# Inverse square roots by GpSimd's power, x's first rows on another queue, and an earlier pass over the down weights

## The diff under test

Four edits: the inverse roots are made by GpSimd's `pow` with exponent -0.5 and one Newton step (on VectorE for the first body, on GpSimd for the others) in the place of a bit seed and three steps; x's first rows are loaded from ScalarE's queue, and the third block of up weights takes their place on SyncE's; ScalarE's first gelu goes ahead of the high parts of the fourth block; and ScalarE's pass over the down weights goes from behind the sixth gelu to behind the third.

```diff
-            sp.dma_start(x_sb[:, 0:ROWS, :, :], x_rows[0:ROWS].rearrange("b p j d -> p b j d")).then_inc(x_loaded, 16)
+            sp.dma_start(up_sb[:, 2, :, :], up_t[:, 2, :, :]).then_inc(up_loaded[1], 16)
             sp.dma_start(up_sb[:, 3, :, :], up_t[:, 3, :, :]).then_inc(up_loaded[2], 16)
             load_rows(1)
...
+            def power(chain):
+                nc.gpsimd.tensor_scalar(ms[:, :], sumsq[:, :], 1.0 / D, EPS, ALU.mult, ALU.add).then_inc(ms_ready, 1)
+                pool_wait(ms_ready, chain + 1)
+                nc.gpsimd.tensor_tensor(rs_next[:, :], ms[:, :], exponent[:, :], ALU.pow).then_inc(power_ready, 1)
+
+            def refine(chain):
+                y, w = rs_next[:, :], newton[:, :]
+                pool_wait(power_ready, chain + 2)
+                nc.gpsimd.tensor_tensor(w, y, y, ALU.mult).then_inc(newton_step, 1)
+                pool_wait(newton_step, 4 * chain + 1)
+                nc.gpsimd.tensor_tensor(w, w, ms[:, :], ALU.mult).then_inc(newton_step, 1)
+                pool_wait(newton_step, 4 * chain + 2)
+                nc.gpsimd.tensor_scalar(w, w, -0.5, 1.5, ALU.mult, ALU.add).then_inc(newton_step, 1)
+                pool_wait(newton_step, 4 * chain + 3)
+                nc.gpsimd.tensor_tensor(y, w, y, ALU.mult).then_inc(newton_step, 1)
...
-            pool.wait_ge(rs_ready, 2)
+            nc.gpsimd.memset(exponent[:, :], -0.5).then_inc(exponent_ready, 1)
+            pool_wait(exponent_ready, 1)
+            pool_wait(sumsq_ready, TILES)
+            power(0)
+            pool_wait(rs_ready, 2)
             with pool.Fori(1, bodies) as i:
                 pool_wait(sumsq_ready, (i + 1) * TILES)
-                rsqrt(i - 1, slice(0, TILES))
-                pool_wait(newton_step, i * (1 + 4 * RSQRT_STEPS))
+                power(i)
+                refine(i - 1)
+                pool_wait(newton_step, 4 * i)
...
             def first_body():
+                gelu_half(0, 0, 0)
                 high_parts(3)
-                gelu_half(0, 0, 0)
                 gelu_half(0, 1, 0)
                 gelu_half(0, 2, 0)
+
+                act.wait_ge(down_loaded, 16)
+                nc.scalar.activation(down_round[:, :, :], down_sb[:, :, :], ACT.Abs,
+                                     accum_out=down_sum[:, :]).then_inc(down_sum_ready, 1)
                 gelu_half(0, 3, 0)
                 gelu_half(0, 0, 1)
                 next_squares(0)
                 gelu_half(0, 1, 1)
-
-                act.wait_ge(down_loaded, 16)
-                nc.scalar.activation(down_round[:, :, :], down_sb[:, :, :], ACT.Abs,
-                                     accum_out=down_sum[:, :]).then_inc(down_sum_ready, 1)
                 gelu_half(0, 2, 1)
...
                 if n == EXTRA:
-                    act.dma_start(up_sb[:, 2, :, :], up_t[:, 2, :, :]).then_inc(up_loaded[1], 16)
+                    act.dma_start(x_sb[:, 0:ROWS, :, :], x_rows[0:ROWS].rearrange("b p j d -> p b j d"))\
+                        .then_inc(x_loaded, 16)
...
             def first_rsqrt():
-                v, y, w = ms[:, :], rs_next[:, :], newton[:, :]
-                dve.wait_ge(sumsq_ready, TILES)
-                nc.vector.tensor_scalar(v, sumsq[:, :], 1.0 / D, EPS, ALU.mult, ALU.add).then_inc(ms_ready, 1)
-                dve.wait_ge(ms_ready, 1)
-                nc.vector.tensor_scalar(y.bitcast(I32), v.bitcast(I32), -0.5, RSQRT_SEED, ALU.mult, ALU.add)\
-                    .then_inc(first_rs_step, 1)
-                for n in range(RSQRT_STEPS):
-                    ...
+                y, w = rs_next[:, :], newton[:, :]
+                dve.wait_ge(power_ready, 1)
+                nc.vector.scalar_tensor_tensor(w, y, -0.5, y, ALU.mult, ALU.mult).then_inc(first_rs_step, 1)
+                dve.wait_ge(first_rs_step, 1)
+                nc.vector.tensor_tensor(w, w, ms[:, :], ALU.mult).then_inc(first_rs_step, 1)
+                dve.wait_ge(first_rs_step, 2)
+                nc.vector.scalar_tensor_tensor(rs[:, :], w, 1.5, y, ALU.add, ALU.mult).then_inc(rs_ready, 2)
```

More of the change, by code:

```diff
@@ L35 @@
 WARM_LONG, WARM_SHORT, WARM_LAST = 5, 1, 2
-RSQRT_SEED = float(0x5F3759DF)
-RSQRT_STEPS = 3
 def gated_ffn(nc, x_rows, x_cols, cond_norm_t, up_t, down_t, out_rows):
@@ L101, in gated_ffn @@
         newton = sb("newton", [P, TILES], F32)
+        exponent = sb("exponent", [P, TILES], F32)
         absmax = sb("absmax", [P, 1], F32)
@@ L171, in gated_ffn @@
         first_rs_step = sem("first_rs_step")
+        power_ready = sem("power_ready")
+        exponent_ready = sem("exponent_ready")
         rs_ready = sem("rs_ready")
```

## The computation

```python
scale = cond @ norm_w.T + 1.0
ms = jnp.mean(x * x, axis=-1, keepdims=True)
h = x * (scale[:, None, :] * jax.lax.rsqrt(ms + EPS))
u = h @ up_w.T
val, gate = jnp.split(u, 2, axis=-1)
h = val * jax.nn.gelu(gate, approximate=False)
hq = act_quant(h)            # per row: 127 / max|h|, rounded
wq = weight_quant(down_w)    # 1 / mean|down_w|, rounded to -1, 0, 1
y = hq @ wq.T
return y + x
```

## Baseline

| what | value |
|---|---|
| time, median of 3 runs | 216.58 us (216.37 to 217.17) |
| the profiled execution | 216.68 us, span 214.9 us |
| PE busy | 209.8 us, 98% of the span |
| DVE busy | 177.7 us, 83% |
| ACT busy | 144.2 us, 67% |
| POOL busy | 24.1 us, 11% |
| granted TensorE clock | full in all slices |
| TensorE's waits after 30 us | none in the list of waits |

### One profiled run, no edit

The page is one execution under the profiler, slowest core; times in us unless marked ns, Lnnn a source line. Parts: engine busy times, 40 slices in busy tenths (PEclk is TensorE's granted clock), DMA queues, the critical chain, the costliest instruction groups (busy, mean ns, idle before and its releaser), DMA issues.

```text
span 214.9 us, 4159 instructions
## 1 busy us (share of the span) xinstructions
PE 209.8 (98%) x1069; PEld 171.9 (80%) x1069; DVE 177.7 (83%) x388; ACT 144.2 (67%) x208; POOL 24.1 (11%) x122
## 2 busy tenths in 40 slices
PE   8999899999999999999999999999999999999994
PEld 4887678888788888888888888888888888888884
DVE  2549999999898958989599877979779895998884
ACT  4475899998667966369575694667753696745631
POOL 1000241001400040001400023000410005000000
PEclk9999999999999999999999999999999999999999
DMA  5975002876478532964438544695229653254564
GB/s 149 355 255 230 0 6 71 270 168 129 98 257 184 146 89 61 257 157 128 97 109 207 148 123 98 231 202 145 65 41 287 156 143 85 73 86 134 171 123 164
DMA packets 75069, 31.69 MB, mean 147 GB/s; under 512 B 64560, under 2 KB 65712, under 8 KB 74928
## 3 DMA queue, kind: packets, MB, share of 16 engines
q1 hardware_dynamic: 74336, 30.36, 52.9%
q10 hardware_dynamic: 720, 1.18, 1.6%
HBM read 19.47 MB, written 12.06 MB: 147 GB/s over the span
## 4 chain that ended last, share of the span: by engine, by line
PE 86%; DMA 4%; DVE 3%; ACT 3%; issue 1%; SPq 1%; DVEq 0%; ACTq 0%
PE gate_ps L485 34%; PE val_ps L485 34%; PE y_ps L512 7%; DMA x_sb<-x_rows 4%; PE setup_ps L512 2%; PE spare_ps L512 2%; PE setup_ps L485 2%; ACT square L607 2%; PE y_ps L430 1%; PE spare_ps L485 1%; ACT down_round L665 1%; DVE up_lo L900 1%; DVE h L815 1%; PE val_ps L598 0%; PE val_ps L583 0%
## 5 line engine op out<-in xcount | busy, mean ns | idle before, releaser
L616 ACT ACTIVATE gelu<-gate_ps,rs 128x512 f32<-128x512 f32 x58 | 38.7, 676 | 31.8 <-PE gate_ps L485 29.1
L815 DVE TENSOR_TENSOR h<-val_ps,gelu 128x512 f32<-128x512 f32 x57 | 38.8, 681 | 17.9 <-PE val_ps L485 13.1
L625 ACT ACTIVATE h_round<-h,round_bias,quant 128x1024 f32<-128x1024 f32 x28 | 34.9, 1245 | 20.4 <-DVE quant L868 20.3
L485 PE MATMUL val_ps<-up_hi,xs_hi 128*128 128x512 f32 (+1 forms) x108 | 42.7, 395 | 0.0
L485 PE MATMUL gate_ps<-up_hi,xs_hi 128*128 128x512 f32 x108 | 42.0, 389 | 0.0
L485 PE MATMUL gate_ps<-up_lo,xs_hi 128*128 128x512 f32 x108 | 42.0, 389 | 0.0
L485 PE MATMUL gate_ps<-up_hi,xs_lo 128*128 128x512 f32 x108 | 42.0, 389 | 0.0
L485 PE MATMUL val_ps<-up_hi,xs_lo 128*128 128x512 f32 (+1 forms) x108 | 41.9, 388 | 0.0
L485 PE MATMUL val_ps<-up_lo,xs_hi 128*128 128x512 f32 (+1 forms) x108 | 41.9, 388 | 0.0
L635 ACT ACTIVATE h_int<-h_round 128x1024 bf16<-128x1024 f32 x30 | 40.9, 1364 | 0.9
L882 DVE STREAM_TRANSPOSE h_blocks<-h_int 128x512 int32<-128x512 int32 x30 | 33.4, 1113 | 1.3 <-ACT h_int L635 0.9
(11 more groups left out here) (146 smaller groups left out, 251.0 us busy)
## 6 DMA issues: line engine op xcount, KB each, us to landing
block_rows<-h_blocks SPq DMA_DIRECT2D x30, 256.0 KB, 2.2
h_q<-block_rows SPq DMA_DIRECT2D x120, 64.0 KB, 2.6
x_sb<-x_rows SPq DMA_DIRECT2D x8, 512.0 KB, 3.7
xt_sb<-x_cols SPq DMA_DIRECT2D x7, 512.0 KB, 4.5
y_rows<-x_sb SPq DMA_DIRECT2D x14, 256.0 KB, 2.3
up_sb<-up_t SPq DMA_DIRECT2D x2, 512.0 KB, 8.1
down_sb<-down_t SPq DMA_DIRECT2D x1, 1024.0 KB, 5.6
up_sb<-up_t ACTq DMA_DIRECT2D x1, 512.0 KB, 8.3
```

What stands on the lines that cost most here:

```text
L485: mm = nc.tensor.matmul(out[:, 0:columns.stop - columns.start], x_part, up_part[:, n, k, columns], start=(m == 0), stop=(m == len(every) - 1))
L616: nc.scalar.activation(gelu[:, gelu_slot(i, j, c), :], pair(i, j, c)[0][:, :], ACT.Gelu, scale=rs[:, j:j + 1]).then_inc(gelu_ready, 1)
L625: nc.scalar.activation(h_round[:, slot, :], h_of(i, j)[:, 0:FF], ACT.Identity, scale=quant[:, j:j + 1], bias=bias[:, :])\
L815: nc.vector.tensor_tensor(rows[:, columns], pair(i, j, c)[1][:, :], gelu[:, gelu_slot(i, j, c), :], ALU.mult)\
```

## A guess before measuring

TensorE was taken to bound the kernel, with only the start able to bring time. Terms of -0.3 (hole), -0.4 (chain) and +0.6 us (x), with some 0.2 of luck either way, gave 216.3 us, range 215.4 to 217.0.

## Timing with the edit

Change in run time: +0.72%.

The changed kernel takes 218.66 us (median of 5 runs, 218.06 to 218.79) against 216.58 us before. The ratio of the runs is 1.0072, with a 95% interval of 1.0046 to 1.0098, or 1.6 us (1.0 to 2.1); it is not the quotient of the two medians, which is 1.0096 and lies inside that interval. The change makes the kernel slower by about 0.7%, where a gain of 0.3 us had been forecast. The profiled execution took 218.06 us, its span is 216.3 us; it is the fastest of the five, and its span is 1.4 us longer than that of before.

What follows compares the result with a forecast made beforehand.

Steps and rivals of the forecast that it cites:

- the hole: TensorE's 1.20 us wait at 27.12 us for ScalarE's down-weights pass: it goes, but only about 0.3 us is won.
- a shorter chain of operations for the inverse roots: First body, from squares to roots: 1.6 to 2.0 us in place of VectorE's 2.2, counted as 0.4 us won.
- a later landing of x: At the start, x's first rows on ScalarE's queue land near 13.2 us instead of 12.62, 0.6 us lost.
- Its frame: TensorE bounds the kernel and waits for nothing after 30.2 us, so only the start can bring time.
- The term for the power: GpSimd's power in the first body's roots, priced by no row, was put at 0.2 to 0.7 us.
- VectorE's scaled columns: Second body's first product also waits for these, ending at 29.86 us, which limits the hole's gain to about 0.3 us.
- The later bodies' shorter chains on GpSimd: After the first body, shorter GpSimd chains free nobody, since TensorE doesn't wait for them; no gain counted.
- The strongest way to the other side: x's 2 KB pieces get a smaller DMA share, landing near 14.5 us: about 217.5 us; over 0.5% slower has chance 0.07.

## Afterwards

### Why the prediction was wrong

The prediction said 216.3 us, from three terms: 0.3 us won at the hole (TensorE's wait of 1.20 us at 27 us for ScalarE's pass over the down weights), 0.4 us won by a shorter chain of operations for the inverse roots, 0.6 us lost by a later landing of x. These add up to 0.1 us less, 216.5 us; the 216.3 is 0.2 us under its own sum. The measured median is 218.66 us, and the ratio to the kernel before is 1.0072 (1.0046 to 1.0098), 1.6 us. Its frame held: what costs lies in the start, VectorE works without a break from the first roots on, and later roots make the first down product (TensorE's first matmul with the down weights) later. All three terms were off, each to the same side.

**The main cause is the later landing of x's first rows, by moving their load to ScalarE's queue.** With only this swap of two loads in the kernel before, the ratio was 1.0072 (1.0050 to 1.0093), the same as with the whole change; with the swap alone undone in the changed kernel it was 0.9998 (0.9979 to 1.0016). The swap moves a block of up weights too, but in none of the eight profiles does the list of waits have TensorE waiting for up weights. The squares of x start right behind its landing, at 12.28 to 12.86 us in the five profiles with the load on SyncE's queue, and at 13.36, 13.77 and 14.39 us in the three with it on ScalarE's: 1.2 us later in the mean (13.84 against 12.61). The prediction took 0.6 us for this step. It had the issue 1.25 us later, at 4.90 us and not at 3.65, and had 0.67 us of that given back by a shorter transfer, as the up block that stood in that place took 8.3 us and x 8.97. The runs show a later issue, at 4.96 to 5.20 us and not at 3.62 to 3.65, and hardly a shorter transfer: 8.54, 8.26 and 9.40 us, against 8.6 to 9.2 on SyncE's queue. The 4.90 was the earliest of the eight issues in that place, which go up to 5.49 us; there the instruction stands on ScalarE behind a table load and two high parts, the second of which waits for its own load. ScalarE's timeline of the kernel after:

```profile
5.19 0.42 ACT L713 ACTIVATE up_hi<-up_sb 128x256 fp32r<-128x256 f32 x1 [0.77 <-DMA up_sb<-up_t]
5.20 0.40 ACTq L715 DMA_DIRECT2D x_sb<-x_rows  x1
```

The wide range of the landings, over a microsecond between executions, was not in the estimate; it took one profile for the landing time.

The Trainium skill, "DMA: Bandwidth & Descriptors", section "Issuing engines are not separate DMA queues", says that DMAs issued by different engines end up on the same 16 DMA engines and interleave. The traces agree: 8.3 to 9.4 us on one queue and 8.6 to 9.2 us on the other for the same 512 KB.

**The term for the power was too small.** The new roots are made by GpSimd's power with one Newton step behind it. The power was put at 0.2 to 0.7 us with no row behind it; it took 1.03 us for 4 elements in each of 128 partitions, where a multiplication of the same shape on GpSimd takes 0.20. With the step from ScalarE's squares to GpSimd (0.20 us) and back to VectorE, the new chain is 2.26 us and the old one 2.24, so the forecast gain of 0.4 us is nothing. With the old roots put back into the changed kernel the ratio was 1.0047 (1.0018 to 1.0077), not clearly different from the 1.0072 of the whole change; these runs can't tell whether the power has a small part in the loss, and the swap alone reaches the whole of it.

**The 0.3 us at the hole were not won.** The step that VectorE's scaled columns, which the second body's first product needs, come next was right: in the changed kernel the wait for them is 1.03 us, where the wait for the pass had been 1.20. The step that failed is that they are the last thing in the way. Behind them stands the first tile's way to the down product: turned by VectorE 15.1 us behind the roots, stored and gathered by DMA, and in place about 23.1 us behind them. These are its rows in the kernel before, the turn and the four gathers (the last two numbers of the first gather row are the start of the first and of the last):

```profile
31.74 1.12 DVE L882 STREAM_TRANSPOSE h_blocks<-h_int 128x512 int32<-128x512 int32 x1
```

```profile
L295 SPq DMA_DIRECT2D h_q<-block_rows x4: 592/624/630, 35.0 to 37.0; - x4
...
DMA to landing us min/median/max: 2.3/2.5/2.7
```

The last gather was issued at 37.0 us and took up to 2.7 us, so it landed up to 39.7 us, and TensorE used it at 39.72. There was next to no slack, and no wait showed it. With the pass moved alone in the kernel before, the ratio was 1.0013 (0.9988 to 1.0038). With the pass moved and the columns made a tile earlier TensorE began the second body at 28.75 us instead of 30.20, then waited 1.49 us for the gathered tile and took it at 39.92 us. And with only the swap undone in the changed kernel TensorE began the second body at 29.75 us, close to the forecast, and then waited 0.54 us for the same tile, whose gathers took up to 3.1 us there, and took it at 40.13 us.

**The sum.** Roots 1.15 us later in the profiled execution, and the first down product 1.14 us later (40.86 against 39.72). From there on the rest of the span is nearly fixed: 175.1 to 175.6 us from the first down product to its end in all eight profiles but one, which has 175.9, with 0.2 to 0.7 us lost at a later gather in some. In the changed kernel's profile that is 0.26 us, which makes up its 1.4 us; the 1.6 us of the ratio hold this with an interval of 1.0 to 2.1. The later bodies' shorter chains on GpSimd (69 instructions, where there were 122) free nobody, as forecast. The strongest way to the other side had been x landing near 14.5 us, with all of VectorE's work behind it, by a smaller share of the DMA engines for x's smaller pieces, at a chance of 0.07 for a time over 0.5% longer. Later roots came, but a smaller share isn't what the traces have in common: two of the three transfers (8.26 and 8.54 us) were shorter than any of the five on SyncE's queue, the third, with the swap alone, was the longest (9.40 us, landing at 14.36), and all three were issued 1.3 to 1.6 us later.

### What to carry to other kernels

When a wait of the busiest engine is to be removed, look not only for the next thing that it would wait for, but for every later product whose input arrives just as it is used: a list of waits shows none of those, and here one of them, a gathered tile with next to no slack at 39.7 us, was worth the whole hole. With the pass and the columns both out of the way it appeared as a wait of 1.49 us, and the time stayed within the noise of the time before (0.9959 to 1.0012).

A load that heads a chain should be issued from the queue that gets to it first. Here the load was issued 1.3 to 1.6 us later and x landed 1.2 us later in the mean, since an engine that also computes got to its DMA instruction late. And when the landing of a load carries the sum, one profile isn't enough: it moved by a microsecond between executions of kernels that load alike.

### What the runs showed of the hardware that was not expected

GpSimd's power takes 1.01 to 1.03 us on 128x4 elements in all three bodies looked at, five times a multiplication there (0.20 us). With its handoffs it is as long as the bit seed and the two Newton steps of VectorE that it replaces (2.26 us for the whole chain, and 2.24 before).

TensorE's early lateness varies between executions. From the busy times by stretch, 8 to 12 us (columns: stretch, its length, then busy us and number of instructions for PE, PEld, DVE, ACT, POOL, the granted clock, DMA share, GB/s), of the kernel before:

```profile
8.00:12.00 4.00, 4.00 (x19) 3.27 (x19) 2.96 (x6) 1.66 (x3) 0.00 (x0) 1.00 0.92 362
```

and of the kernel with the pass alone moved, with two of its matmuls from the timeline:

```profile
8.00:12.00 4.00, 4.00 (x11) 3.19 (x12) 2.44 (x6) 1.80 (x4) 0.00 (x0) 1.00 0.96 364
```

```profile
9.39 0.63 PE L430 MATMUL setup_ps<-up_lo,xs_hi 128*128 128x512 f32 x1
9.82 0.63 PE L430 MATMUL y_ps<-up_lo,xs_hi 128*128 128x512 f32 x1
```

Both have TensorE busy throughout and a granted clock of 1.00 in the record, but 11 matmuls instead of 19, one every 0.43 us and not every 0.23. The other profiles have 14 to 19. In the execution with the pass alone moved TensorE came to the sum of the down weights at 28.08 us, where in the kernel before it had been ready for it at 25.92 (27.12 less the 1.20 of idle time): 2.2 us late, enough to cover both the hole and the wait for the columns (the hole was 1.20 us long, and the columns ended at 30.24 us, where TensorE began the second body at 31.05). The Trainium skill, "TensorE: Matmul & The Clock Gate", section "Wait — 56ns, not 53.3ns?", gives 426.7 ns from start to start for 512 columns in the cold array (1.2 GHz) and 215.7 ns in the warm one (2.4 GHz). The pace of 0.43 us agrees with the first, though the granted clock beside it reads full; what decides when the pace changes was not tried here.
